# A decoder block on eight cores: rotation sums in one instruction, counts applied by ScalarE, unread products ahead of two waits, and new instruction lists

## The edit

**The rotation's sums.** The table in SBUF gets a third part, minus sine, which VectorE makes once (`ropeneg`). VectorE's two instructions of a quad now write the four products so that two lie in front that are to be added to the two behind, the one with a minus already in it. POOL adds 128 x 400 in one instruction.

**The counts.** TensorE's `count.u` also makes the counts as columns, one partition each: 40 products with one-hot blocks as weights and two columns of ones. ScalarE copies these 8 columns (`cntP`), and no longer the two rows. POOL's `round rows` only subtracts and writes `wq`; ScalarE multiplies as it copies the transposed blocks out, with a scale per partition, which takes one instruction per block of 128 columns.

**Unread products.** `WARM` names two steps of TensorE's list, the last two `tT`. Ahead of each, after the claim of its slot and before the wait for its rows, TensorE computes 34 and 24 products of 400 columns from the mask, which nobody reads; the transposes overwrite them. (The branch `early` is not taken with these two entries.)

**The lists.** All five are written anew. The diff is cut to the lines that are not lists, with one line of a list.

```diff
     "pool": units("""
-        0.zero 0.ln.1 1.ln.1 0.qk.0 0.qk.1 0.split.0 0.count.u 0.qk.2 0.qk.3 0.qk.4 0.qk.5 0.qk.6 0.qk.7 0.qk.8
+        0.zero 0.ln.1 1.ln.1 0.qk.0 0.split.0 0.qk.1 0.qk.2 0.count.u 0.qk.3 0.qk.4 0.qk.5 0.qk.6 0.qk.7 0.qk.8
...
+WARM = {(1, ("tT", 0)): 34, (1, ("tT", 1)): 24}
...
-        sincos = sb("sincosT", [P, 2, N], F32)
-        cosT = sincos[:, 1, :]
+        sincos = sb("sin_minus_sin_cosT", [P, 3, N], F32)
+        cosT = sincos[:, 2, :]
...
+                if at in WARM:
+                    wait(pe, claim(at, *unit))
+                    early = g == 0 and what in ("qk", "v")
+                    for _ in range(WARM[at]):
+                        if early:
...
+                        else:
+                            pe.matmul(tile(at, *unit)[0:T, 0, 0:4 * T], idb[0:T, 0:T], maskM[:], start=True, stop=True)
...
+                    if which == "u":
+                        for c in range(CD + FC):
+                            hot, col = (onehot_u, c) if c < CD else (onehot_d, c - CD)
+                            kk = FL if c == CD + FC - 1 else P
+                            for r in range(len(hot)):
+                                k = FL if r == FC - 1 else P
+                                ins = pe.matmul(tile(at, *unit)[0:kk, 0, 2 * P + 2 * c:2 * P + 2 * c + 2], hot[r][0:k, col * P:col * P + kk],
+                                                ones_b[0:k, 0:2], start=(r == 0), stop=(r == len(hot) - 1))
...
-                    w, cnt = (F, cnt4) if unit[1] == "d" else (D, cnt4u)
-                    act.wait_ge(count_rdy, 1 if unit[1] == "d" else 2)
-                    act.activation(cnt.rearrange("p (k n) -> p k n", k=2), ps[:, :, 0:w // 2], ACT.Copy,
-                                   scale=0.25).then_inc(free_sem(at, *unit), 1)
+                    wait(act, filled(at, *unit))
+                    act.wait_ge(count_rdy, 1)
+                    act.activation(cntP[:, 0:CD + FC - 1], ps[:, 0, 2 * P:2 * P + 2 * (CD + FC - 1):2], ACT.Copy, scale=0.25)
+                    act.activation(cntP[0:FL, CD + FC - 1:], ps[0:FL, 0, 2 * P + 2 * (CD + FC - 1):2 * P + 2 * (CD + FC - 1) + 1],
+                                   ACT.Copy, scale=0.25).then_inc(free_sem(at, *unit), 1)
...
-                            act.activation(wT[:, :, c * P:c * P + rows],
-                                           s[:, 0, m * D:(m + 1) * D].rearrange("p (k n) -> p k n", n=P)[:, :, 0:rows], ACT.Copy)
+                            for k in range(CD):
+                                act.activation(wT[:, k, c * P:c * P + rows], s[:, 0, m * D + k * P:m * D + k * P + rows], ACT.Copy,
+                                               scale=cntP[:, k:k + 1])
...
-                    w = wf[3][0:rows, 0:m * cols]
-                    pool.tensor_tensor(w, w, wf[2][0:rows, 0:m * cols], ALU.subtract).then_inc(row_sub, 1)
-                    pool.wait_ge(row_sub, n + 1)
                     if n >= 1:
                         wait(pool, filled(at, "turn rows", n - 1))
...
+                    pool.tensor_tensor(wq[0:rows, 0:m * cols], wf[3][0:rows, 0:m * cols], wf[2][0:rows, 0:m * cols],
+                                       ALU.subtract).then_inc(row_q, 1)
...
-                    pool.tensor_tensor(rsum[:, k, 0, :], rot[:, k, 1, 0, :], rot[:, k, 0, 1, :], ALU.subtract)
-                    pool.tensor_tensor(rsum[:, k, 1, :], rot[:, k, 1, 1, :], rot[:, k, 0, 0, :], ALU.add).then_inc(rope_sum, 1)
+                    pool.tensor_tensor(rsum[:, k, :, :], rot[:, k, 2:4, :], rot[:, k, 0:2, :], ALU.add).then_inc(rope_sum, 1)
...
+                elif what == "ropeneg":
+
+                    dve.wait_ge(rope_ld, 2 * 16)
+                    dve.tensor_scalar(sincos[:, 1, :], sincos[:, 0, :], -1.0, None, ALU.mult).then_inc(rope_neg, 1)
...
-                        ins = dve.scalar_tensor_tensor(out=rot[:, k, :, h, :], in0=ps[:, 0, h * N:(h + 1) * N].unsqueeze(1).broadcast_to([P, 2, N]),
-                                                       scalar=bqs[:, col:col + 1], in1=sincos[:], op0=ALU.add, op1=ALU.mult)
+                        out, table = ((rot[:, k, 1:3, :], sincos[:, 0:3:2, :]), (rot[:, k, 0:4:3, :], sincos[:, 1:3, :]))[h]
+                        ins = dve.scalar_tensor_tensor(out=out, in0=ps[:, 0, h * N:(h + 1) * N].unsqueeze(1).broadcast_to([P, 2, N]),
+                                                       scalar=bqs[:, col:col + 1], in1=table, op0=ALU.add, op1=ALU.mult)
```

162 lines of the change are left out of this document (78 added, 84 removed).

## The program it belongs to

```python
x = x + attn(layernorm(x))          # 32 heads of 64, 8 key/value heads, rotary, causal, one sink per head
x = x + xattn(layernorm(x), ctx)    # 16 heads of 16, keys and values from a 64-wide context, causal
x = x + ffn(layernorm(x))           # gate and up 256 -> 704, down 704 -> 256, fp8-rounded on both sides

def rope(x, cos, sin):
    x1, x2 = split(x, 2)
    return concat([x1 * cos - x2 * sin, x2 * cos + x1 * sin])

def reorder_quantize(x, idx):       # idx may hold a column twice or not at all
    xr = (x / scale)[:, idx]
    ...
```

## Where the time went without the edit

| | |
|---|---|
| median of 3 runs | 228.47 us (227.72 to 234.59) |
| the profiled execution | 226.32 us |
| its span on the slowest core | 223.6 us (the eight cores: 221.1 to 223.6) |
| busy: TensorE, VectorE | 177.7 us, 182.3 us |
| busy: POOL, ScalarE | 108.3 us, 99.4 us |

### Its profile

How to read it: one execution, slowest core, us unless ns; L and a number is a source line. 1 busy time by engine, 2 the same in 40 slices (tenths; PEclk the granted TensorE clock), 3 DMA queues, 4 the chain that set the end, 5 groups by cost and what they waited for, 6 DMA issues and landing times.

```text
span 223.4 us, 4678 instructions; the slowest of 8 cores (221.1 to 223.6 us)
## 1 busy us (share of the span) xinstructions
PE 177.7 (80%) x1693; PEld 151.8 (68%) x1693; DVE 182.3 (82%) x398; ACT 99.4 (44%) x195; POOL 108.3 (48%) x124
## 2 busy tenths in 40 slices
PE   0296388669979999899999999999999888830812
PEld 0175275456868998799878899999889767620501
DVE  6797998799999979989986677736896798789581
ACT  2485482301175947468426425435423344531310
POOL 4229746839969788198531713650133223260000
PEclk9999855999999999999999999999999999995555
DMA  4993656886834356832530002001000000000001
GB/s 131 249 283 126 168 175 159 197 214 132 240 93 140 98 149 163 233 78 76 120 84 1 3 2 69 1 4 37 3 0 4 0 1 4 0 20 18 0 0 37
DMA packets 24168, 19.62 MB, mean 88 GB/s; under 512 B 16422, under 2 KB 20366, under 8 KB 24146
## 3 DMA queue, kind: packets, MB, share of 16 engines
q1 hardware_dynamic: 23602, 17.89, 30.0%
q0 software_dynamic: 544, 1.44, 2.6%
HBM read 14.30 MB, written 4.51 MB: 84 GB/s over the span
## 4 chain that ended last, share of the span: by engine, by line
PE 39%; DVE 23%; POOL 12%; issue 11%; SPq 5%; DMA 5%; ACT 2%; DVEq 0%; POOLq 0%; ACTq 0%
PE slot L590 11%; PE slot L666 8%; DVE rope L1345 5%; PE slot L648 4%; POOL split L425 3%; DMA sincosT<-in_sinT 3%; PE slot L638 2%; SPq L570 2%; POOL ffn_rows L1072 2%; POOL rope_sums L1103 2%; POOL ffn_rows L1025 2%; PE slot L828 2%; PE slot L614 2%; DVE split L425 2%; PE slot L677 2%
## 5 line engine op out<-in xcount | busy, mean ns | idle before, releaser
L590 PE MATMUL slot<-xT_hi,wqk_hi 128*128 128x200 f16 x80 | 22.9, 286 | 9.1 <-DVE rope L1345 4.6
L666 PE MATMUL slot<-V,probs 101*100 101x68 f32 x256 | 24.9, 250 | 0.0
L666 PEld LDWEIGHTS slot<-V,probs 101*100 101x100 f32 x256 | 24.2, 168 | 0.5 <-issue 0.2
L1345 DVE SCALAR_TENSOR_TENSOR rope<-slot,bqk_scaled,sincosT 128x400 f32<-128x400 f32 x40 | 23.0, 623 | 1.3 <-PE slot L590 1.1
L590 PE MATMUL slot<-xT_lo,wqk_hi 128*128 128x200 f16 x80 | 22.8, 286 | 0.0
L590 PE MATMUL slot<-xT_hi,wqk_lo 128*128 128x200 f16 x80 | 22.8, 285 | 0.0
L1102 POOL TENSOR_TENSOR rope_sums<-rope 128x200 f32<-128x200 f32 x20 | 14.8, 741 | 12.6 <-DVE rope L1345 9.0
L957 ACT ACTIVATE split<-rope_sums 128x400 f16<-128x400 f32 x20 | 10.7, 536 | 17.6 <-POOL rope_sums L1103 15.0
L1072 POOL TENSOR_TENSOR ffn_rows<-ffn_rows 128x512 f32<-128x512 f32 (+2 forms) x8 | 11.6, 1453 | 14.3 <-DVE ffn_rows L1182 14.3
L974 ACT ACTIVATE probs<-slot 101x800 f32<-101x800 f32 x16 | 13.4, 838 | 11.5 <-PE slot L644 11.5
L1089 POOL TENSOR_TENSOR rstd<-var_eps,half 100x1 f32<-100x1 f32 (+1 forms) x10 | 6.9, 686 | 23.8 <-DVE var_eps L1288 23.8
(11 more groups left out here) (242 smaller groups left out, 553.0 us busy)
## 6 DMA issues: line engine op xcount, KB each, us to landing
rotated_qk<-split SPq DMA_DIRECT2D x20, 200.0 KB, 2.8
QA<-rotated_qk SPq DMA_DIRECT2D x32, 100.0 KB, 2.8
XK<-in_woT SPq DMA_DIRECT2D x8, 256.0 KB, 4.8
QA<-in_wqkT SPq DMA_DIRECT2D x6, 256.0 KB, 6.4
XK<-in_wqkT SPq DMA_DIRECT2D x4, 256.0 KB, 8.3
...
```

The costliest lines, as they stand in the source:

```text
L590: ins = pe.matmul(out, a(x), b(y), start=(first and i == 0), stop=(last and i == len(pairs) - 1))
L666: ins = pe.matmul(tile(at, *t)[0:T, n // 4, (n % 4) * W:(n % 4) * W + W], PR[kind][j % 2][0:keys, n * T:(n + 1) * T], v, start=True, stop= ...
L1345: ins = dve.scalar_tensor_tensor(out=rot[:, k, :, h, :], in0=ps[:, 0, h * N:(h + 1) * N].unsqueeze(1).broadcast_to([P, 2, N]), scalar=bqs[ ...
```

## A guess before measuring

VectorE bounds to 65 us, TensorE to 199, then a chain of VectorE, ScalarE and TensorE. Terms -2.25 + 0 - 0.4 - 1.84 = -4.5 us: 226.32 to 221.8 profiled, 224.0 as median; range 219.5 to 229.0.

## On the chip

The kernel now needs 2.8% less time.

The changed kernel takes 221.65 us (median of 4 runs, 221.44 to 222.55) against 228.09 (4 runs on the same chip, 227.17 to 234.59): a ratio of 0.972, 95% interval 0.968 to 0.977. Its profiled execution took 221.68 us, with a span of 219.9 on core 2. So it is faster, by 2.8%, and 2.35 us less than forecast.

What follows compares the result with a forecast made beforehand.

Steps and rivals of the forecast that it cites:

- The first hole: VectorE's wait ahead of quad 2 near 20 us: 0.5 to 0.6 us instead of 1.64, -1.0; negated table +0.35.
- The second hole and the clock: VectorE's waits at 38.6 and 40.3 us: -1.2 of 1.75 us, if TensorE's clock stays up from 27 to 40.
- the term of -2.25 us: The start, 10 to 65 us: first hole -1.0, table +0.35, second hole -1.2, less contention with POOL -0.4.
- POOL: One sum per rotation instead of two saves 7.4 us of POOL's time; its busy time falls some 17 us.
- The counts at zero: POOL loses its multiplication by the counts, about 11 us of work, none of it on the path by itself.
- The full stretch at zero: 65 to 199 us, where TensorE sets the pace: change 0, bounds -2 and +3 us.
- the lists bring more: Rival: both holes close, less contention, 2 us of full-stretch idle time go, end gives 2.2; 220.4 us; chance 0.24.
- The end: From 190 us: six transposes moved later, -0.4 us; 34 and 24 unread products keep the clock up, -1.84.
- a sign that I had named myself: Sign of being wrong: TensorE's clock at half past 204 us.
- From the profiled execution to the median: Profiled time forecast 221.8 us; the median of three runs lay 2.15 us above the profiled one, so 224.0.
- the slow case: Rival: unread products at the end run at the lower clock level, 0.335 us each; 232.4 us; chance 0.03.
- new stall of 7 us: Rival: in the full stretch, cross-attention weights late by 7 us stop TensorE; 231 us; chance 0.06.

Runs made afterwards that it cites:

- the second execution: The changed kernel run again with nothing altered, profiled once more; 220.94 us, 0.966 to the kernel before.
- b_counts: The kernel before with only the counts made by ScalarE and the 40 two-column products; 228.67 us, 1.000 to the kernel before.
- c_more_unread: The changed kernel with 80 unread products at five places instead of 34 and 24 at two; 220.83 us, 0.967 to the kernel before.
- a_old_counts: The changed kernel with the counts as before: POOL multiplies by them, no 40 products; 232.86 us, 1.020 to the kernel before.
- b_new_lists: The kernel before with the new lists alone, old sums and counts, no unread products; 231.81 us, 1.013 to the kernel before.

## Looking back

### Why the prediction came out as it did

The time forecast, 224.0 us, was 2.35 too high, and the result lies in the range. By its steps:

- *The first hole.* Quad 2's rotation at 18.5 (18.50), the table at 0.35 (0.26), the hole at 0.5 to 0.6 (0.77). That 18.5 came out to the digit is luck: the 40 loads, taken from the short row at 3.2 us, were 2.13, 0.053 each, so that the counts ended 1 us before their time, and quad 2's products, for which I had the full level, then ran at the lower one and took 1 us more. On the other cores the rotation stands between 17.70 and 19.30. The estimate of 4.3 us from the Trainium skill, TensorE: Matmul & The Clock Gate, section LDWEIGHTS (loading the stationary operand), doesn't hold for these loads; the measurement decides.
- *The second hole and the clock.* TensorE is busy up to 25 us, as said, and the clock between 27 and 40 us is 0.87 here, not the 1.00 that I had listed. The first scores come at 62.6 as a mean of the cores, against "about 63", and at 61.9 in the second execution. The new hole of 2.86 us at 49 was not foreseen, and what it costs was not measured. So the term of -2.25 us was right in sum: -2.0.
- *POOL.* Its busy time falls by 16 us, as said (17), but the sum over 400 columns takes 1.16 us in the mean, where I had its split's 1.01, so that part gives 4.3 us instead of 7.4.
- *The counts at zero.* This step failed, and the right total hides it. I wrote that "nothing of it is on the path by itself", with POOL's waits for VectorE as the reason. For the old lists this is true (b_counts: 1.000). For the new ones the shorter step is what makes them possible: with the step kept the kernel is 5.4% slower by the medians, 3.9% by the mean span of the cores. POOL's waits for VectorE are where it stands idle, and say nothing of who waits for POOL: ScalarE's split (1.74 us), VectorE's normalization, the turning of the rows. I had priced each edit against the kernel before, and had no term for two edits together. Since the change has both, the error stayed out of the sum.
- *The full stretch at zero.* It got 0.9 us shorter between the scores and 0.tT.0 (1.4 in the second execution), inside the bounds of -2 and +3. This is the first part of what was missed; the rival "the lists bring more" had its sign right.
- *The end.* The reorder and the unread products were to give 2.24 us. Taking the unread products out cost 1.3 us and putting them into the kernel before gave 1.8, against 1.84. That the spare time ahead of tT.0 would be 2.2 us was wrong: it was 0.59, since the rows come 6.5 us behind TensorE's last work for group 0 (197.9 to 204.4) instead of 8.0 and the 34 took 5.96; 0.56 of that is one multiplication of VectorE's, 1.45 us beside POOL before and 0.89 now. And "a clock of 1.00 to the end" fails on seven of the eight cores: D.0 is at half rate on four of them, D.1 on three. This touches a sign that I had named myself, a clock at half past 204: it is up at the first transposes and the gate, and half for a part of what follows. It cost nothing that could be measured (c_more_unread).
- *From the profiled execution to the median* I added 2.15 us, which the three runs before seemed to ask for. The profiled execution after, 221.68, lies at the median. In its own terms the forecast was 221.8. So the miss is the gain: 4.5 us were forecast, the two profiled executions show 4.6, and the medians 6.4. The profiled execution before was one of the fastest of its kernel (in the later jobs 226.0 to 229.6 are its usual times), and no trace shows where the others lose. A part is spread: the slowest core stands 2.1 to 3.0 us above the mean of the eight before, and 1.6 now. That the forecast agrees with the profiled time to 0.1 us is therefore worth less than it seems.

The rivals: the unread products ran at the full level (0.17 us apart), so the slow case is out; no new stall of 7 us came, though with the second step kept (a_old_counts, b_new_lists) waits of another kind did. That the lists bring more was the nearest of them: the time is 221.65, it had 220.4.
